# Output product in the bank of the transposes, x2's turn in a claimed bank at the end of a step, VectorE's list and the last body in another order, one of four normalisations on GpSimd

## The chip, the cores and the metric

The kernel runs on one core of a Trainium2 chip. The metric is the device time of one execution in microseconds. Before the change it is 623.73 us, the median of 3 runs (623.5 to 625.26). The core has five engines with a queue each: TensorE (PE), VectorE (DVE), ScalarE (ACT), GpSimd (POOL) and SyncE (SP, which here issues loads). Each works its own list in order and waits for the others by semaphores.

## What is computed

Cross-attention with a gate, then a mixture of experts with a gate, on 32 batches of 128 tokens with 128 features, all float32.

```python
x = x + tanh(g_xattn) * attention(layernorm(x), ctx)     # 16 heads of 64, q from x, k and v from ctx, Wo, bo
xt = layernorm(x).reshape(-1, 128)
logits = xt @ router_w.T                                  # 8 experts
topk_vals, topk_idx = top_k(logits, 2)
g = sigmoid(topk_vals); g = g / (g.sum(-1, keepdims=True) + 1e-10)
out = sum over e of ge[:, None] * ((silu(xt @ w_gate[e]) * (xt @ w_up[e])) @ w_down[e])
return x + tanh(g_ffn) * out
```

## The kernel before

**Stages.** After a prologue (weights turned and split in two parts each, first projections) comes the attention loop: eight bodies of four steps, one batch a step, 32 steps. Then come 80 expert tiles of 128 token rows: 64 for the first 14 units (a unit is two batches), 16 late ones for the last two units. At the end the results are read back, added and stored.

**Token rows.** Per batch, layernorm of the attention's result gives x2 (`rows`). Its logits choose two experts a token; VectorE and TensorE work out the place of each row (`slot`); GpSimd writes the rows to `sorted_rows` in memory with indirect DMAs (`scatter_batch`, L607), two a batch. When the rows of units 0 to 13 are written and the plan of the tiles (which expert, which first row: `count_tiles`, `find_experts`, `find_first_rows`, 14 small steps of VectorE) is ready, SyncE loads the first tile (L467).

**One step on TensorE.** (1) Four groups of transposes (`turn_probs`, L1009), for halves o = 0, 1 and head columns c = 0, 1: the probabilities of batch n into PSUM bank `m_ps[c]`, which ScalarE copies to `pT_buf` (`move_turned`, L730). Behind each group stands one fill, A to D, a projection for a later unit. (2) Fill E: the turn of a later x and ctx (XT) in steps with q = 0, or the ranks (RK) in those with q = 1. (3) The scores of batch n + 2 (L996) into four score banks. (4) The values product of batch n (L1023), half o into `m_ps[o]`, which ScalarE copies to `oT` (`move_values`, L734). (5) Fill F, the turn of x2 of batch n - 1 into `m_ps[0]` (`turn_x2`, L976), fill G. (6) Fill H, the output product WO, sixteen matmuls (L947). (7) The logits of batch n - 1 (`logits`, L981) into `m_ps[1]`.

**Fills** take two banks `pj` in turn. `claim` waits until the bank's last fill has been copied out (`pj_moved`); a fill's even parts are copied by ScalarE (`move`, L698 to L703), the odd ones by VectorE (L1283, L1286). So WO, the eighth fill of a step, waits for the copy of F.

**One step on ScalarE.** The four copies to `pT_buf` with the last five groups of exponentials of batch n + 1 between them (`exps`, L720; a batch has 16, of which `HELD` = 11 are done a step earlier); then three exponentials of batch n + 2, the first copy to `oT`, two exponentials, the second copy, and the rest of the eleven, with the copy of x2T (`move_x2`, L708) among them.

**One step on VectorE**, written out by hand in `body`: `add_attention` (reads WO's bank, L1306), `move_logits` (L1216), `stats_x2` (L1313), the gates (q = 0) or `select` (q = 1, the top two), fill copy B, `stats_x` (q = 1), `norm_x2` (L1203), fill copy D, E, four `find_max` (L1385), `normalize` of half 0 (two reciprocals L1392, two products L1396), `norm_x` (q = 1, L1193), fill copy G, `normalize` of half 1. `norm_x2` waits for `root_x2`.

**One step on GpSimd.** `count_unit` (q = 1), `root_x2` (six small operations, L518 to L523), `root_x` (q = 1), `address_unit` (q = 0), `scatter_batch`, `residual` (q = 1, L571). In the first body it also splits the experts' weights (`split_expert`, L620 and L622).

**What follows the loop.** TensorE waits for the plan and for the rows of tile 0, VectorE does the last attention sum, statistics and gates ahead of its first tile operation.

## Time and profile before

| | |
|---|---|
| median of 3 runs | 623.73 us |
| the profiled execution, its own time | 624.86 us |
| its span, first to last instruction | 623.0 us |
| mean granted TensorE clock | 0.983 |
| TensorE, weight loads | 559.6 us (90%), 492.2 us (79%) |
| VectorE, ScalarE, GpSimd | 455.4 (73%), 432.0 (69%), 272.4 us (44%) |

The profile is of one execution. Busy time of TensorE has the latency of matmuls in it, so two starts tell more than the idle time between them. L with a number is a line of the kernel. "a <-b" behind a row names what ended the idle time before it. The timeline merges instructions of one kind.

### The profile page before, as it was taken

What the parts mean: (1) busy time and instruction counts of PE and PEld (TensorE: products, weight loads), DVE (VectorE), ACT (ScalarE), POOL (GpSimd) and SP (SyncE); (2) the same over time, 40 slices, a digit from 0 to 9 for tenths busy, and PEclk for the clock granted to TensorE, in tenths of its full rate; (3) what the DMA queues carried; (4) which work ended last, traced back from release to release, by engine and by line L of the source; (5) the groups of instructions that cost most, each with busy time, mean ns of one, the idle gap of its engine ahead of it and who ended that gap; (6) DMA issues with size and microseconds to landing.
All of it is one profiled execution on the core that took longest, in us unless ns stands there. A gap on an engine that the chain in (4) does not pass through costs nothing.

```text
span 623.0 us, 17900 instructions
## 1 busy us (share of the span) xinstructions
PE 559.6 (90%) x5099; PEld 492.2 (79%) x5100; DVE 455.4 (73%) x1400; ACT 432.0 (69%) x1630; POOL 272.4 (44%) x573
## 2 busy tenths in 40 slices
PE   2898999999999999999999999999767999999991
PEld 2777888898988889898888989889655887778870
DVE  3688888887787878778787877877763666666676
ACT  2587778788787878778787877888743656555550
POOL 4146532425353342534334253432335664557762
PEclk9999999999999999999999999999987999999996
DMA  7050000000010100001000020000002332253486
GB/s 223 18 166 4 19 1 29 10 27 27 9 35 4 30 25 9 25 9 34 4 30 25 9 60 10 17 9 10 27 27 66 87 86 73 73 137 95 124 279 186
DMA packets 41197, 33.31 MB, mean 53 GB/s; under 512 B 5304, under 2 KB 37184, under 8 KB 41152
## 3 DMA queue, kind: packets, MB, share of 16 engines
q1 hardware_dynamic: 30864, 17.43, 10.8%
q0 software_dynamic: 4608, 9.51, 4.6%
q10 hardware_dynamic: 5680, 5.84, 3.0%
q8 instruction: 20, 0.33, 0.2%
q14 instruction: 25, 0.20, 0.1%
HBM read 19.03 MB, written 13.73 MB: 53 GB/s over the span
## 4 chain that ended last, share of the span: by engine, by line
PE 31%; DVE 23%; issue 22%; POOL 10%; ACT 7%; DMA 3%; POOLq 1%; SPq 1%; DVEq 1%; ACTq 0%
PE pj L1140 5%; DVE p_buf L1396 4%; PE pj L947 4%; ACT p_buf L720 3%; DVE neg_maxa L1385 3%; DVE xn L1193 2%; POOL rs L519 2%; DVE neg_maxb L1385 2%; PE sb L908 2%; PE sa L908 2%; POOL sorted_rows L607 2%; DVE rows L1203 2%; PE pj L908 2%; PE m L1115 2%; DVE qkT L1283 2%
## 5 line engine op out<-in xcount | busy, mean ns | idle before, releaser
L720 ACT ACTIVATE p_buf<-sa,neg_maxa 128x128 f32<-128x128 f32 x256 | 94.7, 397 | 59.8 <-DVE neg_maxa L1385 59.8
L666 POOL DMA_INDIRECT results<-p_buf,places x80 | 77.8, 973 | 49.5 <-issue 26.8
L720 ACT ACTIVATE p_buf<-sb,neg_maxb 128x128 f32<-128x128 f32 x256 | 95.7, 397 | 0.0
L730 ACT COPY pT_buf<-m 128x512 f32<-128x512 f32 x128 | 75.6, 590 | 21.1 <-PE m L1009 21.1
L1009 PE MATMUL m<-ident,p_buf 128*128 128x128 f32 x512 | 79.2, 278 | 7.5 <-DVE lg L1216 6.9
L607 POOL DMA_INDIRECT sorted_rows<-rows,slot x64 | 67.5, 1055 | 31.7 <-issue 18.2
L947 PEld LDWEIGHTS pj<-woT,oT 128*128 128x128 f32 x512 | 59.6, 191 | 25.4 <-ACT v L703 23.4
L947 PE MATMUL pj<-woT,oT 128*128 128x128 f32 x512 | 65.6, 281 | 12.2 <-ACT v L703 10.3
L1009 PEld LDWEIGHTS m<-ident,p_buf 128*128 128x128 f32 x512 | 59.8, 147 | 11.2 <-DVE lg L1216 9.4
L996 PE MATMUL sa<-qkT 64*128 64x128 f32 x512 | 67.0, 280 | 1.0 <-DVE qkT L1283 0.8
L996 PE MATMUL sb<-qkT 64*128 64x128 f32 x512 | 67.3, 280 | 0.0
L996 PEld LDWEIGHTS sa<-qkT 64*128 64x128 f32 x512 | 60.0, 187 | 5.2 <-issue 2.8
L1023 PE MATMUL m<-pT_buf,v 128*64 128x128 f32 x1024 | 63.6, 277 | 0.2 <-issue 0.2
L996 PEld LDWEIGHTS sb<-qkT 64*128 64x128 f32 x512 | 60.1, 187 | 0.0
L720 ACT ACTIVATION_READ_ACCUMULATOR p_buf<-sb,neg_maxb 128x1 f32 x256 | 59.9, 234 | 0.0
L720 ACT ACTIVATION_READ_ACCUMULATOR p_buf<-sa,neg_maxa 128x1 f32 x256 | 59.8, 234 | 0.0
L1023 PEld LDWEIGHTS m<-pT_buf,v 128*64 128x64 f32 x1024 | 55.9, 138 | 4.3 <-issue 0.7
L1203 DVE TENSOR_SCALAR rows<-x_all,mv,rs 128x128 f32<-128x128 f32 (+1 forms) x64 | 19.4, 346 | 53.3 <-POOL rs L523 53.3
L580 POOL TENSOR_TENSOR count<-chosen 128x16 f32<-128x16 f32 x15 | 3.2, 214 | 116.7 <-DVE chosen L1237 116.7
L1283 DVE COPY qkT<-pj 128x512 f32<-128x512 f32 x64 | 43.9, 685 | 8.4 <-PE pj L910 8.0
L1140 PE MATMUL pj<-wd,p_buf 128*128 x320 | 49.1, 276 | 0.1
L518 POOL TENSOR_SCALAR ve<-mv 128x1 f32<-128x1 f32 (+1 forms) x48 | 12.2, 253 | 79.7 <-DVE mv L1315 64.1
(200 smaller groups left out, 1643.8 us busy)
## 6 DMA issues: line engine op xcount, KB each, us to landing
xt<-sorted_rows SPq DMA_DIRECT2D x64, 65.0 KB, 1.9
qkT<-results ACTq DMA_DIRECT2D x7, 512.0 KB, 4.4
x_in<-in_x SPq DMA_DIRECT2D x16, 128.0 KB, 2.2
c_in<-in_ctx SPq DMA_DIRECT2D x16, 128.0 KB, 2.3
out<-qkT ACTq DMA_DIRECT2D x8, 256.0 KB, 2.5
results<-p_buf,places POOLq DMA_INDIRECT x80
sorted_rows<-pad_rows SPq DMA_DIRECT2D x2, 520.0 KB, 5.4
sorted_rows<-pad_rows SPq DMA_DIRECT2D x16, 65.0 KB
```

The costliest lines, as they stand in the source:

```text
L607: nc.gpsimd.indirect_dma_start(sorted_rows[n], bass.IndirectOffsetOnAxis(slot[:, us, b, k:k + 1], axis=0), rows[:, us * UB + b, k, :], Non ...
L666: nc.gpsimd.indirect_dma_start(results, bass.IndirectOffsetOnAxis(places[:, r:r + 1], axis=0), y[:, r, :], None)\
L720: op = nc.scalar.activation(p_buf[:, c, place, i * P:(i + 1) * P], s_ps[o][c][:, i * P:(i + 1) * P], ACT.Exp, bias=neg_max[c][:, o, i:i + ...
L730: nc.scalar.copy(pT_buf[:, o, c, :], m_ps[c][:, :]).then_inc(probsT_ready[c], 1)
L908: nc.tensor.matmul(outp, ll, rh, start=True, stop=False)
L947: mm = nc.tensor.matmul(bank[:, 0:P], oT[:, o, i * P:(i + 1) * P], woT[:, 4 * o + i, :], start=o == 0 and i == 0, stop=o == OB - 1 and i == 3)
L996: mm = nc.tensor.matmul(s_ps[o][c][:, i * P:(i + 1) * P], qq[half, 4 * o + i, tok], kk[half, 4 * o + i, tok], start=True, stop=True)
L1009: mm = nc.tensor.transpose(m_ps[c][:, i * P:(i + 1) * P], p_buf[:, c, (OB * j + o) % PRING, i * P:(i + 1) * P], ident[:, :])
L1023: mm = nc.tensor.matmul(m_ps[o][c * HD:(c + 1) * HD, i * P:(i + 1) * P], v[:, j // UB % BU, j % UB, o, at:at + HD], pT_buf[:, o, c, i * P: ...
L1140: mm = nc.tensor.matmul(y_ps[r % 2][:, 0:P], hidT[:, r % 2, c * P:(c + 1) * P], wd_flat[:, bass.ds(e * (FC * P) + c * P, P)], start=c == 0 ...
L1203: op = nc.vector.tensor_scalar(rows[:, s, k, 0:P], x1_all[:, bass.ds(b * P, P)], mv2[:, 0:1], rs2[:, :], ALU.subtract, ALU.mult)
L1283: nc.vector.tensor_copy(projected(name, part, us), fill_ps[f.bank][:, :]).then_inc(pj_moved[f.bank], 1)
```

## The change

- The output product is no longer a fill. `output` stands after fill G and writes to `m_ps[0]`; `add_attention` reads it there, and the second transposes of the next step wait for that (`out_moved`). Transposes and values change banks: c goes to `m_ps[1 - c]`, o to `m_ps[1 - o]`.
- The turn of x2 is the last fill of the step (X2, slot H). ScalarE copies it at the end of its step. The logits go to the same bank, columns 128 to 135, between fill A and the second transposes of the next step; `move_logits` gives the bank free.
- ScalarE does two exponentials, a copy to `oT`, two, a copy, two and the rest.
- VectorE's order: `add_attention`, `stats_x2`, `move_logits`, `select` or `norm_x`, B, `stats_x` or the gates, D, two maxima, E, two maxima, `norm_x2`, `normalize` 0, G, `normalize` 1. `norm_x` moves from the step with q = 1 to the next with q = 0.
- GpSimd does the product of (o, c) = (1, 1), `normalize_last`, at the end of its step for the next batch.
- Last body: the ranks stand at the ends of steps 1 and 3; step 2 scatters both batches of its unit and step 3 none; step 1 does all 16 exponentials of the last batch; the first normalisation of step 2 comes early, the tile counts go to the start of step 2, the first rows to step 3. The last x2 turns, logits, statistics and gates stand in the first tiles.
- Prologue: `bo_t` earlier on VectorE, fill V 0 ahead of the second scores.

```diff
@@ fills_at
-    if q == 1 and not (first and us == 0 or last and us == BU - 1):
+    if q == 1 and not (first and us == 0 or last):
         slots["E"].append(("RK", 0, us - 1))
...
-    slots["H"].append(("WO", 0, j))
-    if last and j == STEPS - 1:
+    if last and q == 1:
         slots["H"].append(("RK", 0, us - 1))
+    if last and j == 1:
+        slots["H"].append(("CT", 0, 0))
+    if not (first and j == 0):
+        slots["H"].append(("X2", 0, j - 1))
@@ banks
-        gu_ps, xt_ps, ht_ps, y_ps = s_ps[0], m_ps[0], [m_ps[1], s_ps[1][0]], pj
+        gu_ps, xt_ps, ht_ps, y_ps = s_ps[0], m_ps[1], [m_ps[0], s_ps[1][0]], pj
@@ gpsimd body
-                    if not bd.first:
+                    if bd.last and j == 2:
+                        for b in range(UB):
+                            scatter_batch(us, b)
+                    elif not bd.first and not (bd.last and j == 3):
                         scatter_batch(us, q)
                     if q == 1 and not bd.last:
                         residual(bd.unit(us + 2), us, 16 * bd.it + 32)
+                    if not (bd.last and j + 1 >= STEPS):
+                        normalize_last(bd.batch(j) + 1, j + 1)
+
+            def normalize_last(b, j):
+                c, m = 1, (OB * j + 1) % PRING
+                p = p_buf[:, c, m, :].rearrange("p (h k) -> p h k", h=4)
+                pool.wait_ge(rden_ready[c], OB * (b + 1))
+                nc.gpsimd.tensor_tensor(p, p, rden[c][:, m, :].unsqueeze(2).to_broadcast([P, 4, P]), ALU.mult)\
+                  .then_inc(last_ready, 1)
@@ scalar body
-                    exp_new(0, 3)
+                    exp_new(0, 2)
                     move_values(n, 0)
-                    exp_new(3, 5)
+                    exp_new(2, 4)
                     move_values(n, 1)
                     run("F")
-                    exp_new(5, 8)
+                    exp_new(4, 6)
...
-                    if not early:
-                        move_x2(n - 1, m_ps[0])
-                    exp_new(8, 10)
                     run("G")
-                    exp_new(10, HELD)
+                    exp_new(6, 16 if bd.last and j == 1 else HELD)
+                    if not (early or bd.last and j == STEPS - 1):
+                        move_x2(bd.find("X2", 0, j))
@@ tensor body
-                            if o == 0 and not (bd.first and j < 2):
-                                pe.wait_ge(logits_moved if c else x2T_ready, n - 1)
+                            if (o, c) == (0, 1) and not early:
+                                if not (bd.first and j == 1):
+                                    logits(n - 2, bd.find("X2", 0, j - 1))
+                                pe.wait_ge(out_moved, n)
                             turn_probs(n, j, o, c)
...
-                    if not (early or ends):
-                        pe.wait_ge(oT_ready, OB * n + 1)
-                        turn_x2(n - 1, (j - 1) % BB, m_ps[0])
                     run("G")
-                    run("H")
-                    if ends:
-                        turn_x2(n - 1, (j - 1) % BB, m_ps[0])
-                    if not early:
-                        logits(n - 1, m_ps[1])
+                    output(n)
+                    for name, part, ref, f in bd.slot(j, "H"):
+                        if not (bd.last and j == STEPS - 1 and name == "X2"):
+                            fill(name, part, ref, f, bd)
@@ vector body, from its start
-                        add_attention(bd.batch(j - 1), bd.find("WO", 0, j - 1))
+                        add_attention(bd.batch(j - 1))
+                    if not first:
+                        stats_x2(bd.batch(j - 1))
+                    if ends:
+                        normalize_next(0)
+                    if bd.last and j == 2:
+                        gate_unit(bd.unit(us - 2), us)
+                        count_tiles(0)
...
+                    if q == 0 and not (first or bd.last):
+                        norm_x(bd.unit(us + 2), us)
...
+                    run("D")
+                    if not ends:
+                        for c in range(2):
+                            find_max(n + AHEAD, 0, c)
+                    run("E")
+                    if not ends:
+                        for c in range(2):
+                            find_max(n + AHEAD, 1, c)
+                    if bd.last and j == 3:
+                        find_first_rows(0)
                     if not first:
                         norm_x2(bd.batch(j - 1), (j - 1) % BB, None if bd.first or (bd.second and j == 0) else
...
+                    if not ends:
+                        normalize_next(0)
                     run("G")
+                    normalize_next(1)
```

## Rows read from the trace of the kernel before

**Rows 1.** The page's part 1, then part 5: busy us, mean ns, idle before

```profile
PE 559.6 (90%) x5099; PEld 492.2 (79%) x5100; DVE 455.4 (73%) x1400; ACT 432.0 (69%) x1630; POOL 272.4 (44%) x573
...
L720 ACT ACTIVATE p_buf<-sa,neg_maxa 128x128 f32<-128x128 f32 x256 | 94.7, 397 | 59.8 <-DVE neg_maxa L1385 59.8
...
L607 POOL DMA_INDIRECT sorted_rows<-rows,slot x64 | 67.5, 1055 | 31.7 <-issue 18.2
```

**Rows 2.** By stage: length, busy PE, weight loads, DVE, ACT, POOL, clock, DMA

```profile
82.05:433.01 350.96, 337.01 (x3454) 304.16 (x3454) 280.30 (x825) 282.83 (x1118) 137.15 (x356) 1.00 0.07 20
433.01:473.59 40.58, 28.59 (x268) 24.05 (x268) 25.18 (x93) 22.29 (x81) 14.46 (x40) 0.94 0.09 27
473.59:605.00 131.41, 127.27 (x796) 106.26 (x796) 81.38 (x345) 74.89 (x242) 80.34 (x87) 0.98 0.42 118
```

**Rows 3.** Waits from 82 to 433 us: who, for whom: us, times, longest

```profile
ACT p_buf L720 <- DVE neg_maxa L1385: 50.2, 26, 2.7
...
DVE rows L1203 <- POOL rs L523: 42.5, 26, 2.7
...
PE pj L947 <- ACT v L703: 9.7, 21, 0.6
```

**Rows 4.** Timeline of TensorE: start, length, instruction, [idle before it, releaser]

```profile
200.89 0.33 PE L976 MATMUL m<-ident,rows 128*128 128x128 f32 x1 [0.27 <-ACT oT L734]
...
202.56 2.05 PE L947 MATMUL pj<-woT,oT 128*128 128x128 f32 x16 [0.62 <-ACT v L703]
...
206.18 0.65 PE L1009 MATMUL m<-ident,p_buf 128*128 128x128 f32 x4 [0.25 <-DVE lg L1216]
...
215.00 0.27 PE L976 MATMUL m<-ident,rows 128*128 128x128 f32 x1
...
216.04 2.05 PE L947 MATMUL pj<-woT,oT 128*128 128x128 f32 x16
...
229.87 2.05 PE L947 MATMUL pj<-woT,oT 128*128 128x128 f32 x16 [0.63 <-ACT v L703]
...
432.17 0.27 PE L976 MATMUL m<-ident,rows 128*128 128x128 f32 x1
...
433.01 2.05 PE L947 MATMUL pj<-woT,oT 128*128 128x128 f32 x16
```

**Rows 5.** Timeline of VectorE over one pair of steps

```profile
202.35 1.43 DVE L1193 TENSOR_SCALAR xn<-x_in,mv,rs 128x128 f32<-128x128 f32 x2
...
209.64 0.61 DVE L1203 TENSOR_SCALAR rows<-x_all,mv,rs 128x128 f32 x2 [1.24 <-POOL rs L523]
...
211.96 0.68 DVE L1385 TENSOR_REDUCE neg_maxa<-sa 128x4 f32<-128x512 f32 x1
...
217.43 0.69 DVE L1396 TENSOR_TENSOR p_buf<-p_buf,rdenb 128x512 f32<-128x512 f32 x1
...
224.34 0.60 DVE L1203 TENSOR_SCALAR rows<-x_all,mv,rs 128x128 f32 x2 [2.21 <-POOL rs L523]
```

**Rows 6.** Instructions of L1396: ns least/median/most, first and last start

```profile
L1396 DVE TENSOR_TENSOR p_buf<-p_buf,rdena x64: 691/691/1783, 34.2 to 455.5; 128x512 f32<-128x512 f32 x64
```

**Rows 7.** Groups of GpSimd by shape: busy us, mean ns, idle before

```profile
L622 POOL TENSOR_TENSOR wgu_lo<-x_all,wgu_hi 128x512 fp32r<-128x512 f32 x8 | 10.7, 1339 | 0.6
```

**Rows 8.** Timeline of VectorE beside GpSimd's L622 in the third loop step

```profile
66.05 1.78 DVE L1396 TENSOR_TENSOR p_buf<-p_buf,rdenb 128x512 f32<-128x512 f32 x1
```

**Rows 9.** The chain that ended last, 425 to 480 us: start, length, what

```profile
460.37 0.24 DVE first_row L1377
...
468.35 2.40 DMA sorted_rows<-rows,slot
...
471.71 1.75 DMA xt<-sorted_rows
```

**Rows 10.** Timeline of TensorE in the head and in the last body

```profile
49.01 0.41 PE L924 MATMUL pj<-ident,c_in 128*128 128x128 f32 x2 [2.37 <-issue]
...
461.11 2.61 PE L1009 MATMUL m<-ident,p_buf 128*128 128x128 f32 x12 [2.78 <-DVE lg L1216]
```

More of the change, by code:

```diff
@@ L942, in fill @@
                                  [t[:, feat] for t in (w_hi[2], w_lo[2])])
-                elif name == "WO":
-                    pe.wait_ge(oT_ready, OB * (bd.batch(ref) + 1))
-                    for o in range(OB):
-                        for i in range(4):
-                            mm = nc.tensor.matmul(bank[:, 0:P], oT[:, o, i * P:(i + 1) * P], woT[:, 4 * o + i, :],
-                                                  start=o == 0 and i == 0, stop=o == OB - 1 and i == 3)
+                elif name == "X2":
+                    batch = ref if bd is None else bd.batch(ref)
+                    pe.wait_ge(x2_ready, batch + 1)
+                    mm = nc.tensor.transpose(bank[:, 0:P], rows[:, ref % BB, 0, 0:P], ident[:, :])
                 elif name == "RK":
@@ L971, in fill, with output, logits @@
                 mm.then_inc(pj_full, 1)
-            def turn_x2(b, place, bank):
-                pe.wait_ge(x2_ready, b + 1)
-                nc.tensor.transpose(bank[:, 0:P], rows[:, place, 0, 0:P], ident[:, :]).then_inc(x2_turned, 1)
-            def logits(b, bank):
+            def output(b):
+                pe.wait_ge(oT_ready, OB * (b + 1))
+                for o in range(OB):
+                    for i in range(4):
+                        mm = nc.tensor.matmul(m_ps[0][:, 0:P], oT[:, o, i * P:(i + 1) * P], woT[:, 4 * o + i, :],
+                                              start=o == 0 and i == 0, stop=o == OB - 1 and i == 3)
+                mm.then_inc(out_done, 1)
+            def logits(b, f):
                 pe.wait_ge(x2T_ready, b + 1)
-                nc.tensor.matmul(bank[:, 0:E], x2T[:, :], rwT[:, :], start=True, stop=True).then_inc(logits_done, 1)
+                nc.tensor.matmul(fill_ps[f.bank][:, P:P + E], x2T[:, :], rwT[:, :], start=True, stop=True)\
+                  .then_inc(logits_done, 1)
             def scores(m, k, o, needs, early=False):
@@ L1393, in normalize @@
                 for c in range(2):
+                    if (o, c) == BY_POOL and not early:
+                        continue
                     p = p_buf[:, c, m, :].rearrange("p (h k) -> p h k", h=4)
@@ L1466, in body @@
                         stats_x(bd.unit(us + 3), (us + 1) % BU, 16 * ((us + 3) // 2 + 1) + 16 * bd.it)
-                    run("C")
+                    if q == 0 and not bd.first and not (bd.last and j == 2):
+                        gate_unit(bd.unit(us - 2), us)
                     if first:
                         norm_x(2, 0)
+                    run("D")
[8 more added lines that the diff above has]
+                        find_first_rows(0)
                     if not first:
```

156 lines of the change are left out of this document (72 added, 84 removed).

## Prediction

> **What bounds the kernel now.** I read the page's first part, then busy time by stage, then the waits of one stage, then the timeline of one step. TensorE has the most work, 90% of the span [rows 1]. By stage [rows 2]: in the attention loop it is busy 337.01 of 350.96 us, in the last body with the change-over to the expert tiles 28.59 of 40.58, and in the tile stage 127.27 of 131.41. So the loop has 13.95 us to give by this view, the change-over 11.99, the tiles 4. All three are bound by TensorE or by short waits ahead of it. No other engine fills a stage: VectorE has 280.30 and ScalarE 282.83 us in the loop's 350.96.
>
> TensorE's waits in the loop are few and recur: the output product L947 for ScalarE's copy L703 of the values projection (9.7 us in 21 waits) [rows 3], the second turn of a step L1009 for VectorE's copy of the logits (at 206.18), and the turn of x2 L976 for ScalarE's copy L734 (at 200.89) [rows 4]. The long waits of that stage [rows 3] (ScalarE 50.2 us for the maxima, VectorE 42.5 us for GpSimd's root) stand on engines that are not the bound; they matter only as causes of lateness.
>
> **The loop, from one pair of steps.** Two steps take 229.87 - 202.56 = 27.31 us; over the loop it is 350.96 / 13 = 27.00 a pair, as the early ones are shorter. What of it is waiting is seen better from starts than from idle time, since a matmul's latency counts as busy:
> - L947 has to claim the bank that L703 empties. From L976 to L947 it is 1.67 us at 200.89, 1.04 us at 215.00, but 0.84 at 432.17 [rows 4]. So this wait costs 0.83 in one step and 0.20 in the other.
> - L976 needs m_ps[0] emptied by L734: an idle of 0.27 is shown; I take 0.35 a pair with the latency.
> - L1009 at 206.18 waits 0.25 for the logits copy; from starts 0.37.
> Sum 1.75 us, so a pair without them is 25.56.
>
> The change takes the output product out of the claimed banks: it goes to m_ps[0], which it finds empty when both L734 copies are done, and these have to be done anyway. L734 comes one exponential group earlier (four instead of five ahead of the second copy). The claimed bank goes to the small turn after it, 1.9 us later (the length of L947's sixteen products less their latency), when L703 is long done. The turn no longer needs m_ps[0]. So 0.83, 0.20 and 0.35 go. The second turn now waits for VectorE to have read the output (add_attention). VectorE reads L947 in one short operation and has some 1.4 us for it (the x2 turn, the first turn and fill A lie between), so I cost it at nothing if VectorE is on time.
>
> What is new: the logits share the x2 turn's bank, and fill B claims it. Logits are issued just ahead of the second turn, and that turn covers about 0.4 us (its 0.65 at 206.18 less the last one's latency, about 0.27). The product's latency and the copy need about 0.5, my estimate from the same latency and a copy of eight columns. Bounds: 0 where VectorE is idle and quick, 0.5 a step where the copy is late; I take 0.15, as the cover is nearly long enough. That is 0.30 a pair: 25.86 against 27.00. **Thirteen pairs give 14.8 us**.
>
> **VectorE's list.** Now it stands still for GpSimd's root before L1203 (1.24 us at 209.64, 2.21 at 224.34 [rows 5]), and the maxima, on which ScalarE's exponentials hang, stand behind it. In the new order the maxima come first and L1203 after them, when the root has been ready for some microseconds. The exponentials then start about 0.5 us earlier in one step and 1.5 in the other, which is the cover that makes L734 punctual. norm_x (L1193) goes from the end of the odd step, where it took 1.43 us for two beside GpSimd's residual [rows 5], to the even one. One of four normalisations, 0.69 us each [rows 6], leaves VectorE. None of this counts in the sum by itself. From the first maxima at 211.96 to the end of the last normalisation at 218.12 VectorE now works 6.2 us [rows 5]; L1203 comes in (0.6), one product goes out (0.6), so this stays 6.2. It starts about 0.6 us earlier and has to end where the output product ends, as it does now; its result has another microsecond of grace.
>
> **GpSimd's normalisation.** Nearest row: its subtraction on the same shape, 128x512 with two inputs, mean 1339 ns [rows 7]. In its queue it stands behind the two scatters and the residual, and behind it stand the next root (needed now only by L1203, late in the step) and the count. TensorE needs the bank in the fourth turn, about 3.9 us after the output product; GpSimd ends about 1.3 to 1.9 us after it. Margin 2 us, cost nothing.
> VectorE and GpSimd block each other: a VectorE normalisation beside a GpSimd subtraction took 1.78 us at 66.05 [rows 8], against 0.69 alone [rows 6]. VectorE issues its own product right behind the reciprocal and should be first, so that GpSimd waits. The Trainium skill says the same in "SBUF — State Buffer", section "Who interferes with whom": a VectorE instruction with two SBUF inputs and a GpSimd instruction that reads SBUF take turns at a shared port, held for the whole instruction. By that rule, with which the trace agrees (1.78 against 0.69), whatever is issued second loses up to the other's whole length, and the sum would lose what rival one loses.
>
> **The last body and the change-over.** The chain [rows 9] says what releases the tiles: the last scatter of batch 27 (468.35, 2.40 us to land), then the tile load (471.71, 1.75 us), while the plan was ready at 460.61. Ahead of it TensorE waited 2.78 us at 461.11 for VectorE, which was working on that plan [rows 10]. The change scatters both batches in step 2, one step earlier; the ranks move to the end of step 1; half the plan moves to step 3, behind that step's select. Late next are three things. VectorE's list in step 2 is about 9.5 us long against some 8.5 on TensorE, so the second turn of step 3 still waits, about 1 us. GpSimd's last bank stands behind four scatters (67.5 + 18.2 us for 64, so 1.3 each with their issue [rows 1]), and the fourth turn waits about 1.3 more. And ScalarE does sixteen exponentials in one go in step 1, five more than before at that place, up to 0.4 us each [rows 1]: about 1.2 us of waiting ahead of the second turn of step 2. The plan then ends about 3.5 us before TensorE has done the last output product, and the load is covered. Counted by step, the first tile's turn comes about 8.8 us earlier than 473.59 relative to the end of batch 28. Bounds: nothing, and all 11.99 us of idle. I take **8.8**. In the tiles, a small turn, a logits product, the last statistics and the gates are new: **0.6 back**.
>
> **The head.** bo_t is made some 15 us earlier, so GpSimd's residual and first splits no longer collide with VectorE's first normalisations (up to 1.78 us each [rows 6]) and the chain statistics, root, norm_x for unit 2, on which TensorE waits 2.37 us at 49.01 [rows 10], begins about 2 us earlier. One values fill covers a wait before the second scores. Bounds 0 and 3 us; I take **2.0**. In the first two loop steps later splits now stand behind a GpSimd normalisation; of their about 1.7 us of waiting I take **1.0**.
>
> **Sum** against the profiled execution (span 623.0, its time 624.86, so 1.86 around it): 14.8 + 8.8 - 0.6 + 2.0 + 1.0 = 26.0 us, giving 598.9. The median of the runs shown is 623.73, 1.1 below that execution; this could move the result down by as much. I say 599.
>
> **Rivals.**
> 1. Blocking eats the move: GpSimd is first, VectorE's product waits up to 1.3 us a step, its list no longer fits, and about half of the loop's waits stay. A pair is then 26.4: 599 + 7 = 606. For it: the 1.78 us row. Against: VectorE is the earlier one by order. Chance 0.12.
> 2. The new bank chain replaces the old: fill B waits 0.5 us each step for the logits copy. 599 + 0.35 x 28 = 609. For it: the row 206.18 shows that copy as the late one even now. Against: VectorE stood still for 1.2 to 2.2 us then. Chance 0.14.
> 3. The change-over gives half, as VectorE's and GpSimd's lists in steps 2 and 3 are longer than counted: 603.5. Chance 0.10.
> 4. Slower: the GpSimd queue. If the scatters end so late that its normalisation comes after the fourth turn, TensorE stands each step. It decides from 2 us of lateness on; to be slower than before it must cost 26 us in 28 steps, so 0.93 a step: the bank 2.9 us later than I have it, time about 626 or more. For it: in odd steps the scatters end only some 12 us after the step's start and the residual follows. Chance 0.06.
> 5. The change does not do what it says: the waits stay with other names, and the time is within 0.3%. Against: the three waits are on banks which the diff really frees. Chance 0.03.
> The forecast itself has 0.55.
>
> **Numbers.** Low end: no new wait at fill B (-4) and the clock, which fell in the change-over (0.94 there [rows 2]), holding (-1): 594. High end: rivals 1 and 2, 610. Measurement of this kernel tells about 0.3% from no change. Slower has rival 4 and a little for what I did not see, 0.07; same 0.03; faster 0.90.
>
> **What would show it.** The wait of L947 for L703 gone; L947 about 0.8 us after the last values fill; pairs of 25.9 us; L1203 without idle; the turn after the logits with at most 0.15 us; GpSimd's 128x512 product of 1.3 to 1.9 us, ended before the fourth turn; the first tile's turn about 26 us before 473.59; TensorE busy about 96% to 98% of the loop. I am wrong if a wait for last_ready or for the logits copy appears each step, or if ScalarE's or VectorE's busy time passes 95% of the loop.

## The result, and the profile after

The changed kernel takes 584.5 us (median of 4 runs, 582.65 to 585.68), the one before 623.92 beside it: ratio 0.936, interval 0.933 to 0.939. The forecast was 599.0 with a range of 594 to 610. The sign was right, the size was not: the time fell by 39 us where 26 were forecast.

The page's part 1 and the head of part 4 of the changed kernel; its profiled execution took 585.68 us:

```profile
span 583.8 us, 17874 instructions
...
PE 545.2 (93%) x5099; PEld 495.8 (85%) x5100; DVE 431.8 (74%) x1369; ACT 435.0 (75%) x1630; POOL 315.7 (54%) x604
...
PE 88%; ACT 4%; DVE 3%; issue 2%; DMA 2%; POOL 0%; POOLq 0%; SPq 0%; ACTq 0%; DVEq 0%
```

Busy time by stage of the changed kernel, cut at the same events as [rows 2] (third and 29th output product, first tile's turn); columns as there:

```profile
77.49:403.55 326.06, 325.94 (x3455) 308.29 (x3454) 264.69 (x801) 285.75 (x1119) 173.83 (x382) 1.00 0.07 21
403.55:435.51 31.96, 27.53 (x267) 24.13 (x265) 21.84 (x79) 22.80 (x83) 17.71 (x36) 0.95 0.13 36
435.51:566.92 131.41, 126.40 (x801) 105.15 (x800) 83.81 (x358) 75.18 (x243) 82.63 (x93) 1.00 0.42 118
```

TensorE now stands 0.12 us in the loop's 326.06. Against [rows 2], from the starts of the output products and of the tiles' turns in the two traces:

| stretch | before | after | gain | forecast |
|---|---|---|---|---|
| to the first output product | 55.10 | 52.75 | 2.35 | 2.0 |
| first two steps | 26.95 | 24.74 | 2.21 | 1.0 |
| loop, 26 steps | 350.96 | 326.06 | 24.90 | 14.8 |
| last body and change-over | 40.58 | 31.96 | 8.62 | 8.8 |
| tiles to the end | 149.4 | 148.3 | 1.1 | -0.6 |

So ten of the thirteen missing microseconds are in the loop. The waits of the loop after, 77 to 404 us (who, for whom: us in total, times, longest):

```profile
POOL p_buf L660 <- DVE rdenb L1418: 60.4, 15, 5.2
ACT p_buf L737 <- DVE neg_maxa L1411: 25.5, 26, 1.2
...
DVE qkT L1306 <- PE pj L926: 22.2, 39, 1.4
DVE neg_maxa L1411 <- PE sa L1017: 20.0, 26, 0.8
```

ScalarE's wait for the maxima is halved, from 50.2 us [rows 3] to 25.5, VectorE's wait of 42.5 us for GpSimd's root is gone, and what VectorE waits for now is TensorE. No row has a matmul waiting, and of TensorE's weight loads, which have rows of their own (PEld), one waits 0.3 us for a copy. One step on TensorE after, start and length (L993 is the output product, L962 x2's turn, L1001 the logits, L1033 a probabilities' turn):

```profile
203.13 1.95 PE L993 MATMUL m<-woT,oT 128*128 128x128 f32 x16
...
215.61 1.95 PE L993 MATMUL m<-woT,oT 128*128 128x128 f32 x16
217.40 0.27 PE L962 MATMUL pj<-ident,rows 128*128 128x128 f32 x1
...
218.65 0.28 PE L1001 MATMUL pj<-rwT,x2T 128*128 128x8 f32 x2
218.79 0.64 PE L1033 MATMUL m<-ident,p_buf 128*128 128x128 f32 x4
219.19 0.39 PE L924 MATMUL pj<-xcT_hi,wk_lo 128*128 128x256 f32 x1
```

From start to start, the two steps of a pair compare as follows (us; before from 202.56 and 216.04 [rows 4], after from 203.13 and 215.61):

| part of a step | before | after | gain a pair |
|---|---|---|---|
| output product | 1.89, 1.89 | 1.78, 1.79 | 0.21 |
| logits (after: x2's turn) and first turn | 0.53, 0.53 | 0.46, 0.46 | 0.14 |
| fill A (after: and the logits) | 1.20, 0.79 | 0.93, 0.93 | 0.13 |
| second turn to the scores | 4.00, 3.85 | 3.93, 4.02 | -0.10 |
| scores | 2.11, 1.98 | 1.99, 1.99 | 0.11 |
| values product to the output product | 3.75, 4.79 | 3.39, 3.39 | 1.76 |

The sum is 2.25, the pair 27.31 before and 25.06 after. Most of it lies between the start of the values product and that of the output product.

### The profile page after: what moved, and what is told of

The parts are those of the page before. It is cut to its first block, busy times and chain, and to the rows that moved or that the text cites. A ratio compares the mean times of both kernels' runs of the same rounds, so it can differ in the third digit from the quotient of the medians.

```text
span 583.8 us, 17874 instructions
## 1 busy us (share of the span) xinstructions
PE 545.2 (93%) x5099; PEld 495.8 (85%) x5100; DVE 431.8 (74%) x1369; ACT 435.0 (75%) x1630; POOL 315.7 (54%) x604
## 4 chain that ended last, share of the span: by engine, by line
PE 88%; ACT 4%; DVE 3%; issue 2%; DMA 2%; POOL 0%; POOLq 0%; SPq 0%; ACTq 0%; DVEq 0%
PE m L1047 10%; PE sa L1017 10%; PE m L1033 10%; PE m L993 9%; PE pj L924 9%; PE pj L926 7%; PE pj L925 7%; PE pj L1158 6%; ACT p_buf L737 2%; PE sa L924 2%; PE sb L924 2%; PE m L1133 2%; PE sb L926 2%; PE sb L925 2%; PE sa L926 2%
## 5 line engine op out<-in xcount | busy, mean ns | idle before, releaser
L737 ACT ACTIVATE p_buf<-sa,neg_maxa 128x128 f32<-128x128 f32 x256 | 92.4, 377 | 31.1 <-DVE neg_maxa L1411 31.1
L737 ACT ACTIVATE p_buf<-sb,neg_maxb 128x128 f32<-128x128 f32 x256 | 93.7, 381 | 0.0
L747 ACT COPY pT_buf<-m 128x512 f32<-128x512 f32 x128 | 77.2, 604 | 2.5 <-PE m L1033 2.0
L660 POOL TENSOR_TENSOR p_buf<-p_buf,rdenb 128x512 f32<-128x512 f32 x31 | 40.4, 1304 | 70.9 <-DVE rdenb L1418 70.8
L1033 PE MATMUL m<-ident,p_buf 128*128 128x128 f32 x512 | 77.8, 275 | 0.8 <-ACT pT_buf L747 0.8
L993 PEld LDWEIGHTS m<-woT,oT 128*128 128x128 f32 x512 | 61.9, 191 | 4.2 <-ACT oT L751 1.9
L993 PE MATMUL m<-woT,oT 128*128 128x128 f32 x512 | 62.5, 275 | 1.4 <-ACT oT L751 1.4
L1411 DVE TENSOR_REDUCE neg_maxa<-sa 128x4 f32<-128x512 f32 x64 | 44.0, 687 | 25.4 <-PE sa L1017 25.3
L1033 PEld LDWEIGHTS m<-ident,p_buf 128*128 128x128 f32 x512 | 60.2, 146 | 1.6 <-issue 1.6
L737 ACT ACTIVATION_READ_ACCUMULATOR p_buf<-sb,neg_maxb 128x1 f32 x256 | 55.9, 218 | 0.0
L737 ACT ACTIVATION_READ_ACCUMULATOR p_buf<-sa,neg_maxa 128x1 f32 x256 | 55.1, 215 | 0.0
L751 ACT COPY oT<-m 128x512 f32<-128x512 f32 x64 | 37.7, 589 | 16.1 <-PE m L1047 15.4
```

The source lines that it names most:

```text
L737: op = nc.scalar.activation(p_buf[:, c, place, i * P:(i + 1) * P], s_ps[o][c][:, i * P:(i + 1) * P], ACT.Exp, bias=neg_max[c][:, o, i:i + ...
L747: nc.scalar.copy(pT_buf[:, o, c, :], m_ps[1 - c][:, :]).then_inc(probsT_ready[c], 1)
L993: mm = nc.tensor.matmul(m_ps[0][:, 0:P], oT[:, o, i * P:(i + 1) * P], woT[:, 4 * o + i, :], start=o == 0 and i == 0, stop=o == OB - 1 and ...
L1033: mm = nc.tensor.transpose(m_ps[1 - c][:, i * P:(i + 1) * P], p_buf[:, c, (OB * j + o) % PRING, i * P:(i + 1) * P], ident[:, :])
```

## The experiments

All changes to "the changed kernel" or to "the kernel before" are one edit each unless said otherwise. The ratio is to the kernel before on the same chip; the loop's length is read from each profile as above.

| kernel | median us | ratio, interval | loop us |
|---|---|---|---|
| before | 623.92 | | 350.96 |
| before, maxima first | 613.78 | 0.983, 0.980 to 0.987 | 340.26 |
| before, GpSimd normalises | 624.64 | 0.999, 0.997 to 1.001 | 347.37 |
| before, both | 605.98 | 0.969, 0.966 to 0.971 | 333.01 |
| changed | 584.50 | 0.936, 0.933 to 0.939 | 326.06 |
| changed, VectorE normalises all | 603.87 | 0.967, 0.964 to 0.969 | 342.65 |
| changed, norm_x2 early | 604.12 | 0.968, 0.965 to 0.971 | 335.42 |
| changed, norm_x late | 601.33 | 0.962, 0.959 to 0.964 | 341.70 |
| changed, logits late | 597.19 | 0.956, 0.953 to 0.960 | 337.14 |
| changed, claim restored | 591.93 | 0.947, 0.944 to 0.949 | 332.17 |
| changed, bias late | 588.58 | 0.941, 0.939 to 0.944 | 326.09 |
| changed, scatter as before | 592.08 | 0.946, 0.944 to 0.949 | 325.84 |
| changed, exponentials split | 583.99 | 0.934, 0.933 to 0.936 | 325.72 |
| the same, last bank on VectorE | 583.93 | 0.934, 0.932 to 0.937 | 325.81 |

**One piece of VectorE's order, the maxima first, in the kernel before.** VectorE's copies of fills D and E move with them.

```diff
-                    if not first:
-                        norm_x2(...)
                     run("D")
                     run("E")
                     if not (bd.last and j + AHEAD >= STEPS):
-                        for o in range(OB):
-                            for c in range(2):
-                                find_max(n + AHEAD, o, c)
+                        for c in range(2):
+                            find_max(n + AHEAD, 0, c)
+                    if not first:
+                        norm_x2(...)
+                    if not (bd.last and j + AHEAD >= STEPS):
+                        for c in range(2):
+                            find_max(n + AHEAD, 1, c)
```

> The kernel before, with one edit: VectorE does norm_x2 between the first and the second pair of maxima instead of ahead of all four. Nothing else moves, the output product still claims the bank that ScalarE's values copy empties. Theory A (bank claims carry the loop's gain): ScalarE's exponentials start earlier, but the output product still waits for a copy that starts only when the values fill has ended, so at least 0.3 us of the wait stays in each step; the time falls by 4 to 8 us, to 616-620. Theory B (VectorE's order carries it: the copies were late only because the exponentials waited for late maxima): most of the 24.9 us that the loop gave come back with this edit alone, the time falls by 15 to 20 us, to 604-609. Rival C: norm_x2 later makes the root's or the store's chain late and the time stays within 2 us of before.

613.78 us, between the two theories: a gain of 10.7 us in the loop. The waits of TensorE in a stretch of it (150 to 400 us):

```profile
PE m L1009 <- DVE lg L1216: 4.7, 9, 0.5
PE pj L947 <- ACT v L703: 1.9, 10, 0.2
```

Of the two steps of a pair, the one that took 13.83 us (216.04 to 229.87 [rows 4]) fell to 12.61, while the other, 13.48 us before (202.56 to 216.04), rose to 13.75. The idle time ahead of the output product shrank to at most 0.2 us, while the wait for the copy of the logits, 0.25 us at 206.18 [rows 4], grew to 0.5. So most of the wait for L703 was never the price of the claim. It was ScalarE being late for want of maxima.

The step of 13.75 us has a cause of its own. VectorE, then GpSimd, in this kernel:

```profile
200.26 1.07 DVE L1396 TENSOR_TENSOR p_buf<-p_buf,rdena 128x512 f32<-128x512 f32 x1
201.26 1.21 DVE L1396 TENSOR_TENSOR p_buf<-p_buf,rdenb 128x512 f32<-128x512 f32 x1
```

```profile
199.70 0.97 POOL L607 DMA_INDIRECT sorted_rows<-rows,slot  x1 [0.30 <-issue]
200.70 1.22 POOL L571 TENSOR_TENSOR x_all<-x_in,bo_t 128x256 f32 x1
```

VectorE's last two products of the step now stand beside GpSimd's second scatter and its residual. They take 1.07 and 1.21 us where one alone takes 0.69, and the residual 1.22 for 0.73; VectorE reads the output that much later. In the loop's first pair, where they do not meet (residual at 92.92), the products take 0.73 and 0.68 us and the step 13.00. So in most pairs about 0.75 us is lost by that meeting.

**GpSimd's normalisation alone, in the kernel before.** `normalize_last` and its semaphore as in the change, nothing else:

```diff
                         residual(bd.unit(us + 2), us, 16 * bd.it + 32)
+                    if not (bd.last and j + 1 >= STEPS):
+                        normalize_last(bd.batch(j) + 1, j + 1)
```

> The kernel before, with one edit: GpSimd normalises the bank (1, 1) of the probabilities instead of VectorE. Theory A: TensorE waits for banks that ScalarE and the logits copy empty, not for VectorE's normalisation, so the time stays within 2 us of before (622-626). Rival: GpSimd's root comes later behind this product of 1.3 us, and VectorE, which waits for the root ahead of the maxima in this order, is later by about as much: 5 to 15 us slower. Rival: VectorE's relief of 0.6 us a step is what the loop wanted: up to 8 us faster.

Within the first theory: 0.999. The loop gives 3.6 us, the stretch before the third output product takes 4.2 back.

**Both** diffs above, in the kernel before.

> The kernel before with both edits of the runs before this one: norm_x2 (now the reader of GpSimd's root) stands behind the first pair of maxima and behind the copies of fills D and E, and GpSimd normalises the bank (1, 1). The output product still claims the values bank, the x2 turn still uses a bank of the probabilities' turns. Theory A (the two edits help each other: with the maxima first, VectorE is late at the end of every second step, and the step showed 1.48 us from fill A to the second turn where 0.79 are clean; one product fewer removes it): pair of steps near 25.65, loop 334, time 604 to 608. Rival B (the gains only add, 0.983 and 0.999): 613 to 615. What is then left to the changed kernel's loop of 326.06 is the share of the bank moves.

605.98 us, as the first theory had it. Pairs are 25.60 us. The loop gives 17.95 us, 3.7 more than the 10.7 and 3.6 of the two edits alone. With the maxima first, the step in which VectorE meets GpSimd took 13.75 us; with one product fewer on VectorE's list it takes 13.00, and only one product there is still stretched (1.05 to 1.08 us). What is left to the changed kernel's 326.06 is 6.95 us.

**The claim restored, in the changed kernel.**

```diff
                     run("G")
+                    for _, _, _, f in bd.slot(j, "F"):
+                        pe.wait_ge(pj_moved[f.bank], f.moved)
                     output(n)
```

> The changed kernel, with the output product waiting also for ScalarE's copy of the values fill ahead of it, as the kernel before had it; everything else is the changed kernel's. Theory A (with punctual exponentials the copy ends at about the time at which the product may start, so the claim by itself costs only the latency of a semaphore): 0.1 to 0.15 us a step, 587 to 589. Rival B (my prediction: the claim is worth 0.83 and 0.20 us in a pair, so 13.4 us in the loop): 597 to 599. Rival C: 584 to 586, nothing.

591.93 us, outside all three: the ratio is 0.0105 higher than the changed kernel's, 6.6 us, and the loop is 6.11 us longer, 0.235 a step. ScalarE's copy of the values fill, then TensorE's matmul and its weight loads, in this kernel:

```profile
192.41 0.59 ACT L720 COPY v<-pj 128x512 f32<-128x512 f32 x1
```

```profile
193.05 2.05 PE L993 MATMUL m<-woT,oT 128*128 128x128 f32 x16
```

```profile
193.05 1.86 PEld L993 LDWEIGHTS m<-woT,oT 128*128 128x128 f32 x16 [0.41 <-ACT v L720]
```

and the same copy and weight loads in the changed kernel:

```profile
215.12 0.59 ACT L720 COPY v<-pj 128x512 f32<-128x512 f32 x1
```

```profile
215.38 1.98 PEld L993 LDWEIGHTS m<-woT,oT 128*128 128x128 f32 x16
```

The product starts 1.65 us after the start of fill F (191.40) where the changed kernel has 1.50 (215.61 less 214.11), and takes 2.05 us where that has 1.95. The wait is a real one, though small. The copy ends at 193.00 and the product starts 0.05 us later; in the changed kernel the same copy ends at 215.71, 0.10 us after the product has started. So the claim costs 0.15 us ahead of the product. The other 0.10 us go with the weights: unclaimed, the first load stands 0.23 us ahead of the first matmul (215.38), claimed it has to wait as well (193.05).

The matmul row shows no idle time, because the last matmul of fill G counts as busy until 193.07. The weight loads' waits of this kernel's loop, and those of the kernel before, show it in all 26 steps:

```profile
PEld m L993 <- ACT v L720: 10.8, 26, 0.4
```

```profile
PEld pj L947 <- ACT v L703: 21.3, 26, 1.1
```

Pairs are 25.55 us, and the same 2.05 stands at every output product of [rows 4], each of which starts 0.04 to 0.06 us behind the end of the copy.

**The logits late, in the changed kernel.**

```diff
-                                if not (bd.first and j == 1):
-                                    logits(n - 2, bd.find("X2", 0, j - 1))
                                 pe.wait_ge(out_moved, n)
                             turn_probs(n, j, o, c)
+                            if (o, c) == (0, 1) and not early and not (bd.first and j == 1):
+                                logits(n - 2, bd.find("X2", 0, j - 1))
```

> The changed kernel with the logits product after the second turn of the probabilities, right ahead of fill B, instead of ahead of that turn. The cover of the logits' copy before fill B's claim falls from about 0.55 us to 0.14. Theory A (the claim is real and was only covered; the copy is ready about 0.5 us after the logits' start): fill B waits 0.3 to 0.4 us a step, 28 steps, 593-596. Rival B: VectorE's copy is queued elsewhere in the step and its place does not matter: 584-586.

597.19 us, a little above the first theory's range: 12.5 above the changed kernel by the ratios, 0.43 us a step in the loop. TensorE, then VectorE, in this kernel:

```profile
198.53 0.29 PE L1001 MATMUL pj<-rwT,x2T 128*128 128x8 f32 x2
199.07 0.39 PE L924 MATMUL pj<-xcT_hi,wk_lo 128*128 128x256 f32 x1 [0.26 <-DVE lg L1238]
```

```profile
198.85 0.17 DVE L1238 COPY lg<-pj 128x8 f32<-128x8 f32 x1 [0.31 <-PE pj L1001]
```

The claim of fill B is real. Its copy ends 0.49 us after the logits' start and lets the fill start at 0.54. In the changed kernel the same 0.54 lie between 218.65 and 219.19 and are filled by the logits' own 0.14 and the second turn's 0.40: nothing is lost, and nothing is to spare.

**All four normalisations on VectorE, in the changed kernel.**

```diff
-                    if not (bd.last and j + 1 >= STEPS):
-                        normalize_last(bd.batch(j) + 1, j + 1)
...
-                    if (o, c) == BY_POOL and not early:
-                        continue
```

TensorE's wait for this bank goes back to VectorE's semaphore with it.

> The changed kernel with VectorE doing all four normalisations (GpSimd none). Theory A: VectorE has 61 us of idle time in the loop's 326 and waits there for TensorE, so 28 more products of 0.6 us cost nothing: 584-586. Rival B: the relief at the end of the step is what makes the maxima and the fourth turn punctual: 0.3 us or more a step, 592 or more. Rival C: blocking at the shared port is what GpSimd's product costs now: without it the time falls by 1 to 3 us.

603.87 us, 18.9 above the changed kernel by the ratios: the first theory fell and the second (592 or more) held. Steps are 12.89 and 13.5 us, for 12.49 and 12.57. TensorE, VectorE and GpSimd in this kernel:

```profile
203.90 0.66 PE L1028 MATMUL m<-ident,p_buf 128*128 128x128 f32 x4 [0.36 <-DVE x_all L1324]
```

```profile
201.48 0.97 DVE L1417 TENSOR_TENSOR p_buf<-p_buf,rdena 128x512 f32<-128x512 f32 x1
202.37 1.22 DVE L1417 TENSOR_TENSOR p_buf<-p_buf,rdenb 128x512 f32<-128x512 f32 x1
203.51 0.34 DVE L1324 SCALAR_TENSOR_TENSOR x_all<-m,tgates,x_all 128x128 f32 x1
```

```profile
201.83 1.20 POOL L574 TENSOR_TENSOR x_all<-x_in,bo_t 128x256 f32 x1
```

One product more, and VectorE reads the output (L1324) 3.29 us after the product started at 200.22, where the changed kernel has 2.24 (217.85 less 215.61). The second turn and then fill B wait for it. Not all of that is the product's own 0.6 us: in the longer step it meets the residual (L574) and takes 1.22. In the loop's first pair, which has no stretched product, that step is 13.26 us and not 13.5, so the meeting has some 0.25 us of the 1.3 that a pair lost. VectorE is idle for 61 us of the loop, but at other places of the step.

**norm_x late, in the changed kernel.**

```diff
-                    if q == 0 and not (first or bd.last):
-                        norm_x(bd.unit(us + 2), us)
                     run("B")
...
                     if not ends:
                         normalize_next(0)
+                    if q == 1 and not (bd.last or bd.ending and us == 1):
+                        norm_x(bd.unit(us + 3), (us + 1) % BU)
                     run("G")
                     normalize_next(1)
```

> The changed kernel with norm_x (two instructions of 0.78 us for the next unit) back at the end of the odd step, between the two normalisations, as before, instead of in the middle of the even one. Theory A (VectorE's last product of a step must end with the output product; every instruction put ahead of it delays the reading of the output and so the second turn, as the kernel with four normalisations on VectorE showed with 1.31 us a pair for one product more in each step): 1.2 to 1.5 us a pair of steps, 16 to 20 us, 600 to 604. Rival B: VectorE's 61 us of idle time cover it, 584 to 586.

601.33 us, as the first theory had it, but not for its reason alone. VectorE and GpSimd in this kernel:

```profile
195.16 0.59 DVE L1215 TENSOR_SCALAR xn<-x_in,mv,rs 128x128 f32<-128x128 f32 x2
...
196.47 2.20 DVE L1424 TENSOR_TENSOR p_buf<-p_buf,rdena 128x512 f32<-128x512 f32 x1
198.59 0.34 DVE L1329 SCALAR_TENSOR_TENSOR x_all<-m,tgates,x_all 128x128 f32 x1
```

```profile
196.38 0.74 POOL L574 TENSOR_TENSOR x_all<-x_in,bo_t 128x256 f32 x1
197.06 1.05 POOL L660 TENSOR_TENSOR p_buf<-p_buf,rdenb 128x512 f32<-128x512 f32 x1
```

and the same place in the changed kernel:

```profile
216.91 0.98 DVE L1424 TENSOR_TENSOR p_buf<-p_buf,rdena 128x512 f32<-128x512 f32 x1
217.85 0.35 DVE L1329 SCALAR_TENSOR_TENSOR x_all<-m,tgates,x_all 128x128 f32 x1
```

```profile
217.28 1.21 POOL L574 TENSOR_TENSOR x_all<-x_in,bo_t 128x256 f32 x1
218.46 1.03 POOL L660 TENSOR_TENSOR p_buf<-p_buf,rdenb 128x512 f32<-128x512 f32 x1
```

Counted from the output product's start (194.69 and 215.61), VectorE's last product starts 0.48 us later, as norm_x stands ahead of it, and takes 1.22 more, because GpSimd's residual (L574) got in 0.09 us ahead of it and GpSimd's own normalisation went right behind. Ten such products of 2.05 to 2.20 us stand in this kernel; the changed kernel's longest is 0.99. That is rival one, met by moving VectorE's list by half a microsecond.

**norm_x2 early, in the changed kernel.**

```diff
                         norm_x(2, 0)
+                    if not first:
+                        norm_x2(...)
                     run("D")
...
                         find_first_rows(0)
-                    if not first:
-                        norm_x2(...)
```

> The changed kernel with norm_x2, the one that waits for GpSimd's root, back ahead of fill D's copy and of all maxima. Theory A (VectorE's and ScalarE's punctuality is what the loop lives on, since TensorE stands only 0.12 us in its 326 us and has no slack for them): the exponentials start 0.5 to 1.5 us later, part of it is covered by ScalarE's 25 us of idle time, 0.2 to 0.7 us a step remain, 590 to 604. Rival B (my prediction's account: the bank moves alone free the loop and the order counts nothing by itself): 584 to 586.

604.12 us, 19.8 above the changed kernel by the ratios, at the upper end of the first theory's range. VectorE and ScalarE in this kernel:

```profile
192.34 0.60 DVE L1225 TENSOR_SCALAR rows<-x_all,mv,rs 128x128 f32 x2 [2.23 <-POOL rs L526]
...
193.46 0.68 DVE L1411 TENSOR_REDUCE neg_maxa<-sa 128x4 f32<-128x512 f32 x1
```

```profile
194.18 0.37 ACT L737 ACTIVATE p_buf<-sa,neg_maxa 128x128 f32<-128x128 f32 x1 [2.54 <-DVE neg_maxa L1411]
```

Of the profile's 17.3 us, 9.4 are in the loop, 3.9 in its first two steps, 3.6 in a wait of TensorE for the first tile's load.

**The bias late, in the changed kernel.**

```diff
-            nc.vector.tensor_scalar(bo_t[:, :], bo_b[:, :], tgates[:, 0:1], None, ALU.mult).then_inc(bias_ready, 1)
             for k in range(1, 4, 2):
                 move("QK", k, prologue_fill("QK", k), 0)
...
+            nc.vector.tensor_scalar(bo_t[:, :], bo_b[:, :], tgates[:, 0:1], None, ALU.mult).then_inc(bias_ready, 1)
             normalize(0, 0, 0)
```

> The changed kernel with bo_t back at its old place in VectorE's head, some 15 us later. Theory A (my prediction: GpSimd's residual and first splits, which wait for bo_t, collide with VectorE's first normalisations): the first output product starts 1.5 to 2.5 us later than 52.75, 586 to 587. Rival B: the 2.35 us of the head come from the other edits there (one of the first four banks on GpSimd, the fill ahead of the second scores, the logits' and output's banks): the first output product within 0.5 us of 52.75, time 584 to 585.

588.58 us. The first output product starts at 54.20, 1.45 us later and so at the lower edge of the first theory. But in eight of the nine other kernels with the changed head it starts between 50.58 and 53.15, and in the ninth (four normalisations on VectorE) at 55.28, so a single profile says little; the ratio is 0.005 higher (3.2 us), and its interval touches the changed kernel's. The bias's place is worth something like 1.5 to 3 us.

**The last scatter as before, in the changed kernel.**

```diff
-                    if bd.last and j == 2:
-                        for b in range(UB):
-                            scatter_batch(us, b)
-                    elif not bd.first and not (bd.last and j == 3):
+                    if not bd.first:
                         scatter_batch(us, q)
```

> The changed kernel with the last body's scatters as before: the second of its two batches is scattered in step 3 and not in step 2. Theory A (the tile load hangs on the last scatter, as the chain before showed with 2.40 and 1.75 us): GpSimd issues that scatter behind its last normalisation, at about 429.3, lands near 434.3, the load near 436, the first tile's turn 1 to 2 us later than 435.51: 585.5 to 587. Rival B: with its queue free earlier GpSimd is done at the same time and only the fourth turn gains: 584 to 585.

592.08 us, 6.4 above the changed kernel by the ratios, three times what I had expected at most. The chain that ended last in this kernel, start, length, what:

```profile
431.65 1.09 POOL sorted_rows L610
...
433.04 2.60 DMA sorted_rows<-rows,slot
...
436.60 1.79 DMA xt<-sorted_rows
```

and TensorE there, then its clock (the eighth column) in the 21.5 us after:

```profile
438.52 0.45 PE L1130 MATMUL m<-ident,xt 128*128 128x128 f32 x1 [6.37 <-DMA xt<-sorted_rows]
```

```profile
438.52:460.00 21.48, 20.66 (x113) 16.98 (x113) 12.18 (x52) 10.89 (x36) 11.19 (x18) 0.83 0.31 73
```

The scatter does not stand behind the last normalisation alone, as I had it (429.3), but behind the count and the root as well, in GpSimd's order, and starts at 431.65. TensorE stands 6.37 us, the change-over is 5.41 us longer and the time from the first tile on 2.0 (150.3 against 148.3). The granted clock is 0.83 on the mean in the stretch after the wait, so between the levels of 1.2 and 2.4 GHz, where the changed kernel's is 1.00, the upper level, from the first tile on; a turn of 0.31 us (435.51 there) takes 0.45.

**The last exponentials split, in the changed kernel.**

```diff
-                        if not (bd.last and j + AHEAD >= STEPS):
+                        if not (bd.last and j + 1 >= STEPS):
                             exps(n + 1, j + 1, range(HELD + a, HELD + b), bd.first and j == 0)
...
-                    exp_new(6, 16 if bd.last and j == 1 else HELD)
+                    exp_new(6, HELD)
```

> The changed kernel with the last batch's sixteen exponentials split over two steps as all others are (eleven and five) instead of sixteen in one go at the end of the last body's step 1. Theory A: the wait of 1.24 us ahead of the logits at 419.40 is ScalarE's five extra exponentials ahead of the x2 copy; it goes, and 0.5 to 1.2 us come back: 583.3 to 584. Rival B: the five exponentials then stand in step 2 and delay the values copies or the scores of step 3 by as much: 584.5 to 585.5.

And with the last bank on VectorE, on top of the split:

```diff
-                    if not (bd.last and j + 1 >= STEPS):
+                    if not (bd.last and j + 2 >= STEPS):
                         normalize_last(bd.batch(j) + 1, j + 1)
...
-                            normalize(n + 1, j + 1, o)
+                            normalize(n + 1, j + 1, o, early=bd.last and j + 2 >= STEPS and o == 1)
```

> The changed kernel with two edits at its end: the last batch's exponentials split over two steps (the run before showed that the 1.24 us wait ahead of the logits goes, and that 1.71 us of waiting for GpSimd's last bank comes in its place), and that last bank normalised by VectorE, which had 1.97 us of idle time there. Theory A: the 1.71 us wait goes, the tiles then wait for their load or for VectorE's split of the rows: 0.5 to 1.5 us below the split alone, 582.5 to 583.5. Rival B: VectorE's product delays add_attention, which the second turn of that step already waited 0.4 us for, or the tiles wait for the load: no change from the split alone, 583.7 to 584.5.

583.99 us, inside the first theory's range, and 583.93 us, inside the second's; neither can be told from the changed kernel's 584.50. TensorE in the changed kernel and with the split, at the same logits and at the fourth turn of the last step:

```profile
419.40 0.39 PE L1001 MATMUL pj<-rwT,x2T 128*128 128x8 f32 x2 [1.24 <-ACT x2T L725]
```

```profile
417.58 0.39 PE L1001 MATMUL pj<-rwT,x2T 128*128 128x8 f32 x2
...
428.79 0.66 PE L1033 MATMUL m<-ident,p_buf 128*128 128x128 f32 x4 [1.71 <-POOL p_buf L660]
```

The wait of 1.24 us goes, and 1.71 for GpSimd's last bank come, as TensorE is now at that turn before GpSimd has four scatters and its product done. The first tile's turn is at 434.28 rather than 435.51. With that bank on VectorE the 1.71 go too, 0.97 us for VectorE's reading of the output comes in their place, and the tiles start at 433.98. From the 29th output product to the first tile's turn the three kernels take 31.96, 31.25 and 30.44 us: each cure of 1.2 to 1.7 us bought 0.7 to 0.8 there, too little to show in the medians.

## Why the prediction was wrong

- **The step that failed is the loop's term**, 27.00 to 25.86 a pair; it went to 25.08, so 24.9 us and not 14.8. The 0.78 us have two parts. First, the pair without waits was put at 25.56 by taking the 0.84 us from x2's turn to the output product [rows 4, at 432.17] as free of waits, since the matmul's row has no idle time. The weight load of that product shows that it waited too:

```profile
433.01 1.08 PEld L947 LDWEIGHTS pj<-woT,oT 128*128 128x128 f32 x9 [0.30 <-ACT v L703]
```

  The product there starts 1.65 us after the start of fill F (431.36), with x2's turn in between. With the claim restored it is 1.65 without that turn, and without the claim 1.50. Together with the 0.10 us of the weights that is 0.25 a step, and the 25.55 a pair with the claim restored are the prediction's 25.56. Second, the 0.30 us a pair for fill B's new claim were 0: the need, 0.5, was right (0.54 measured), but the cover was taken as the turn's 0.4 without the logits' own 0.14.
- **The three waits were rightly named, their cause only in part.** I put 0.83, 0.20 and 0.35 us a pair down to claimed banks and held that VectorE's order counts nothing by itself. The maxima first and GpSimd's product, without any bank moved, give 17.95 of the loop's 24.90 us; the rest is 6.95, and the claim restored takes 6.11. The last 0.8 us, with ScalarE's new order of exponentials among what could explain it, were not taken apart. So the forecast's gain was for the most part ascribed to the wrong edit. Each of the VectorE edits, undone by itself, costs 9.4 to 16.6 us of loop.
- **"Its result has another microsecond of grace"** held for the changed kernel and hid how narrow the place is: VectorE's reading of the output comes right behind, and one product more costs 16.6 us.
- **First two steps**: 2.2 us for my 1.0. With the maxima first and GpSimd's product alone they take 25.48 us for 26.95, so 1.5 of the 2.2 come from these two edits; I had counted only later splits.
- **The head**: 2.35 for 2.0; the runs bear the bias out only roughly.
- **The change-over**: 8.62 for 8.8, but of the three waits that I named one came: 1.24 us (419.40) for my 1.2 behind the sixteen exponentials. The second turn of step 3 did not wait for VectorE, and GpSimd's last product ended before the fourth turn, because the first wait had delayed TensorE; the split brought the other out with 1.71 us for my 1.3. So the sum was right with two terms of it absent, partly by luck. TensorE also stood 0.69 and 0.68 us ahead of the last two output products for ScalarE's copies to `oT`, which the sum did not have. The scatter was the right cause, but undoing it costs 6.4 us, as the load waits in its turn.
- **The tiles** gave 1.1 us and did not cost 0.6. The clock was 1.00 there against 0.98 [rows 2]; that TensorE stands less ahead of them fits, and the scatter's run shows the reverse (0.83 after 6.37 us of standing).
- **Rivals.** One (the port) did not happen: L1424's longest is 0.99 us, and GpSimd's product takes 1.03 to 1.49; moving norm_x back makes it happen. Two (fill B) did not, with nothing to spare. Three did not: the change-over gave 8.62 of 8.8. Four (the GpSimd queue) did not: its product ended before the fourth turn in every step. Five did not: the ratio is 0.936. The range failed because its low end took only the new wait and the clock as errors on that side, and not the baseline of 25.56, on which thirteen pairs hang.

The Trainium skill, "SBUF — State Buffer", section "Who interferes with whom", says that a VectorE instruction with two inputs in SBUF and a GpSimd instruction that reads SBUF contend for a shared port, that it is an exclusive lock, and that the order of issue decides who is blocked. By that rule, the 2.20 us product is one of 0.69 that lost the port to L574, issued 0.09 us earlier; the trace agrees, and adds that VectorE, already waiting, did not get in between two GpSimd instructions that followed each other. In the changed kernel the order is the other one: VectorE's product is issued 0.37 us ahead of L574 (216.91 and 217.28), and L574 is the one that takes 1.21 us for its 0.74.

## What to carry to other kernels

A matmul without idle time ahead of it may still have waited: here a claim cost 0.25 us a step, and only the weight loads' rows showed it (26 waits, 10.8 us). Compare also the end of the copy that an instruction needs with its start: a product that always starts 0.05 us behind the same copy is waiting for it. So take the clean length of a step from a place where nothing is claimed, or measure it with the claim taken off. When an engine waits for a copy, ask whether the copy is late by its own length or because its engine waited for a third one; the cure for the second lies in that third engine's order, and costs no bank. Share of busy time says little about a list with a due time in it: VectorE was 19% idle, and one product more a step cost 16.6 us of the loop, part of it because the product met a GpSimd instruction there.

## What was not expected of the hardware

A copy that ended 0.10 us after TensorE could have gone on cost 0.25 us: the product started 0.05 us behind its end, so 0.15 late, and a group of sixteen matmuls took 2.05 us in place of 1.95, its first weights no longer loaded 0.23 us ahead. A 128x512 VectorE product of 0.69 us took 2.20 us while two GpSimd instructions (0.74 and 1.05) ran one after the other; two such products beside a scatter and a residual took 1.07 and 1.21, and the residual 1.22 for 0.73. After 6.37 us of standing, TensorE ran the next 21.5 us at a mean granted clock of 0.83.
